# Layer 2's experts by halves of the tokens, with the router's products behind three tiles of inner rows

## What was changed

Only the stage `layer2_experts` changes, beside a memset of a buffer that is no longer needed. The rows of z are signalled by halves and turned by halves. TensorE starts the inner rows on the first half's columns, and the router's products follow three tiles of them. Statistics, variances and roots are taken for each half; the norm of the inner pieces goes to GpSimd (8 pieces), ScalarE (8 and 6) and VectorE (10). The two filler products ahead of the transposes are gone, and three of the 13 behind the last output product. The choice takes the largest logits with comparisons in place of `max` and `max_index` on the probabilities, in two parts: the logits are scaled between the statistics of two tiles, and the choice comes after VectorE's share of the norm. The last norm multiplies by its gain ahead of the root and adds into x with one operation for each tile, and GpSimd's add of the bias waits for both halves of the rows.

```diff
...
-    mine = {e: [(t, k) for t in range(T) for k in range(NE2) if (k < 2 or k == 2 and t % 2 == 1) == (e == "dve")] for e in ("dve", "act")}
+    mine = dict(pool=[(t, k) for t in range(HT) for k in (0, 1)],
+                act=[(t, k) for t in range(HT) for k in (2, 3)] + [(t, k) for t in range(HT, T) for k in ((3,) if t % 2 else (2, 3))],
+                dve=[(t, k) for t in range(HT, T) for k in ((0, 1, 2) if t % 2 else (0, 1))])
+    normed = dict(pool=pool_normed, act=act_normed, dve=dve_normed)
     jobs = [(j, c) for j in range(halves) for c in range(2 * NE2)]
 
...
         @block.tensor
         def _(pe):
-            keep_busy(nc, net, 0, 6)
-            pe.wait_ge(var_ready, 1)
-            keep_busy(nc, net, 0, 6)
-            pe.wait_ge(rows_ready, 1)
-            pe_turn_rows(nc, net, z, (6, 7), turned)
-            pe.wait_ge(cols_ready, halves)
-            pe.wait_ge(router_ready, 2)
-            for t in range(T):
-                nc.tensor.matmul(net.ps[:, LOGITS, t * NE2:(t + 1) * NE2], zT[:, t * P:(t + 1) * P], router_g, start=True, stop=True)
-            nc.tensor.matmul(net.ps[:, LOGITS, T * NE2:(T + 1) * NE2], net.ones[:], router_b, start=True, stop=True).then_inc(logits_ready, 1)
-            for t in range(T):
+            def hidden(t):
                 if t >= 3:
                     pe.wait_ge(hid_copied, t - 2)
                 for half in range(2):
                     last = nc.tensor.matmul(net.ps[:, 2 * (t % 3) + half, :], zT[:, t * P:(t + 1) * P],
                                             net.w2f["in"][:, half * BANK:(half + 1) * BANK], start=True, stop=True)
                 last.then_inc(hid_in, 1)
-            pe.wait_ge(hid_copied, T)
-            keep_busy(nc, net, 7, 2)
+            keep_busy(nc, net, 0, 6)
+            pe.wait_ge(var_ready, 1)
+            keep_busy(nc, net, 0, 6)
+            for j in range(halves):
+                pe.wait_ge(rows_ready, j + 1)
+                pe_turn_rows(nc, net, z, (6 + j,), turned, (j,))
+            pe.wait_ge(cols_ready, 1)
+            for t in range(3):
+                hidden(t)
+            pe.wait_ge(cols_ready, halves)
+            pe.wait_ge(router_ready, 2)
+            for t in range(T):
+                nc.tensor.matmul(net.ps[:, LOGITS, t * NE2:(t + 1) * NE2], zT[:, t * P:(t + 1) * P], router_g, start=True, stop=True)
+            nc.tensor.matmul(net.ps[:, LOGITS, T * NE2:(T + 1) * NE2], net.ones[:], router_b, start=True, stop=True).then_inc(logits_ready, 1)
+            for t in range(3, T):
+                hidden(t)
             for i in range(len(jobs) + 4):
                 if i < len(jobs):
                     j, c = jobs[i]
+                    if i == 0:
+                        pe.wait_ge(hid_copied, T - 1)
+                    if i == 2:
+                        pe.wait_ge(hid_copied, T)
                     if i >= 3:
                         pe.wait_ge(hid_ready, i - 2)
-                    for t in range(4 * j, 4 * j + 4):
-                        for engine, normed in (("dve", dve_normed), ("act", act_normed)):
+                    for t in range(HT * j, HT * j + HT):
+                        for engine in mine:
                             if (t, c // 2) in mine[engine]:
-                                pe.wait_ge(normed, mine[engine].index((t, c // 2)) + 1)
+                                pe.wait_ge(normed[engine], mine[engine].index((t, c // 2)) + 1)
                         last = nc.tensor.transpose(net.ps[:, i % 3, (t % 4) * P:(t % 4 + 1) * P], hid[:, t, c * P:(c + 1) * P], net.ident[:])
                     last.then_inc(hid_turned, 1)
                 if i >= 4 and i % 2 == 1:
@@ -2155,13 +2137,13 @@
                     pe.wait_ge(hid_ready, 2 * n + 2)
                     if n >= 3:
                         pe.wait_ge(summed, n - 2)
-                    for t in range(4):
+                    for t in range(HT):
                         for c in range(2):
                             last = nc.tensor.matmul(net.ps[:, 3 + n % 3, t * P:(t + 1) * P],
-                                                    hidT[:, 2 * e + c, (4 * j + t) * P:(4 * j + t + 1) * P],
+                                                    hidT[:, 2 * e + c, (HT * j + t) * P:(HT * j + t + 1) * P],
                                                     net.w2f["out"][:, 2 * e + c, :], start=c == 0, stop=c == 1)
                     last.then_inc(out_ready, 1)
-            keep_busy(nc, net, 7, 13)
+            keep_busy(nc, net, 7, 10)
 
         @block.scalar
...
@@ -2173,77 +2155,146 @@
             for j in range(halves):
                 act.wait_ge(turned, j + 1)
                 nc.scalar.copy(zT[:, j * BANK:(j + 1) * BANK], net.ps[:, 6 + j, :]).then_inc(cols_ready, 1)
+
+            def copy_hidden(t):
+                act.wait_ge(hid_in, t + 1)
+                nc.scalar.copy(hid[:, t, :], net.ps[:, 2 * (t % 3):2 * (t % 3) + 2, :].rearrange("p b n -> p (b n)")).then_inc(hid_copied, 1)
+
+            def seeds(j):
+                act_rsqrt_seed(nc, act, link, net, HT * NE2, var_ready, 3 + j, seed_ready, HT * NE2 * j)
+
+            def normalise(cuts):
+                for t, e in cuts:
+                    i = t * NE2 + e
+                    act.wait_ge(rstd_ready, t // HT + 1)
+                    nc.scalar.activation(cut(t, e), cut(t, e), ACT.Identity, scale=net.rstd[:, i:i + 1],
+                                         bias=net.shift[:, i:i + 1]).then_inc(act_normed, 1)
+            first, second = ([(t, e) for t, e in mine["act"] if t // HT == j] for j in range(halves))
+            for t in range(5):
+                copy_hidden(t)
             act.wait_ge(exp_in, 1)
             e2 = net.small["e"][:, :, 0:NE2]
             nc.scalar.activation(e2, e2, ACT.Exp).then_inc(exp_out, 1)
-            for t in range(T):
-                act.wait_ge(hid_in, t + 1)
-                nc.scalar.copy(hid[:, t, :], net.ps[:, 2 * (t % 3):2 * (t % 3) + 2, :].rearrange("p b n -> p (b n)")).then_inc(hid_copied, 1)
-            act_rsqrt_seed(nc, act, link, net, T * NE2, var_ready, 3, seed_ready)
-            act.wait_ge(rstd_ready, 1)
-
-            def normalise(ts):
-                for t, e in mine["act"]:
-                    if t in ts:
-                        i = t * NE2 + e
-                        nc.scalar.activation(cut(t, e), cut(t, e), ACT.Identity, scale=net.rstd[:, i:i + 1],
-                                             bias=net.shift[:, i:i + 1]).then_inc(act_normed, 1)
-            normalise(range(0, HT))
+            seeds(0)
+            copy_hidden(5)
+            normalise(first[0:2])
+            copy_hidden(6)
+            normalise(first[2:4])
+            copy_hidden(7)
+            normalise(first[4:])
+            seeds(1)
             for i, (j, c) in enumerate(jobs):
-                if i == 6:
-                    normalise(range(HT, T))
+                if i == 4:
+                    normalise(second)
                 act.wait_ge(hid_turned, i + 1)
                 nc.scalar.activation(hidT[:, c, j * BANK:(j + 1) * BANK], net.ps[:, i % 3, :], ACT.Relu,
                                      scale=net.col("L2_ln_g", c), bias=net.col("L2_ln_b", c)).then_inc(hid_ready, 1)
                 if j == 1 and c == 4:
-                    act_rsqrt_seed(nc, act, link, net, HT, var_ready, 4, seed_ready)
-            act_rsqrt_seed(nc, act, link, net, HT, var_ready, 5, seed_ready)
+                    act_rsqrt_seed(nc, act, link, net, HT, var_ready, 5, seed_ready)
+            act_rsqrt_seed(nc, act, link, net, HT, var_ready, 6, seed_ready)
 
         @block.gpsimd
         def _(pool):
-            pool.wait_ge(rows_ready, 1)
+            pool.wait_ge(rows_ready, halves)
             nc.gpsimd.tensor_tensor(net.x_all, net.x_all, net.row("L2_on_b", 0).unsqueeze(1).to_broadcast([P, T, D]),
                                     ALU.add).then_inc(biased, 1)
+            pool.wait_ge(rstd_ready, 1)
+            for t, e in mine["pool"]:
+                i = t * NE2 + e
+                nc.gpsimd.tensor_scalar(cut(t, e), cut(t, e), net.rstd[:, i:i + 1], net.shift[:, i:i + 1], ALU.mult, ALU.add).then_inc(pool_normed, 1)
 
         @block.vector
         def _(dve):
             link = linker(dve, dve_link)
+            r = net.small
             dve_stats(nc, link, net, rows_of(net.x_all), T, 1e-5, var_ready)
             dve_rsqrt(nc, dve, link, net, T, seed_ready, 1, net.rstd[:, 0:T])
             dve_normed_var(nc, link, net, T, 1e-5, var_ready, AGAIN)
-            dve_normalise(nc, net, rows_of(z), rows_of(net.x_all), T).then_inc(rows_ready, 1)
+            for t in range(T):
+                last = nc.vector.tensor_scalar(z[:, t, :], net.x_all[:, t, :], net.mv[:, t, 0:1], net.rstd[:, t:t + 1], ALU.subtract, ALU.mult)
+                if t % HT == HT - 1:
+                    last.then_inc(rows_ready, 1)
             again = net.shift[:, 0:T]
```

(91 more changed lines are left out.)

## The computation

```python
def _L2_ffn_ref(h, router_w, rn_g, rn_b, w1, ln_g, ln_b, w2, on_g, on_b):
    ...
    h_norm = layer_norm(h, rn_g, rn_b)
    g = jax.nn.softmax(jnp.einsum('bsd,ed->bse', h_norm, router_w), axis=-1)
    top2_w, top2_idx = jax.lax.top_k(g, 2)
    top2_w = top2_w / (jnp.sum(top2_w, axis=-1, keepdims=True) + EPS_GATE)
    hid = jnp.einsum('bsd,edh->bseh', h, w1)
    hid = jax.nn.relu(layer_norm(hid, ln_g, ln_b))
    expert_out = jnp.einsum('bseh,ehd->bsed', hid, w2)
    idx = jnp.broadcast_to(top2_idx[..., None], top2_idx.shape + (D,))
    top2_out = jnp.take_along_axis(expert_out, idx, axis=-2)
    out = jnp.sum(top2_out * top2_w[..., None], axis=-2)
    return layer_norm(out, on_g, on_b)
...
    x = x + _L2_ffn_ref(_layernorm(x, axis=-1), ...)
```

## The kernel as it stood

| what | value |
|---|---|
| time, median of 3 runs (lowest to highest) | 996.24 us (994.99 to 997.51) |
| time of the profiled execution | 995.55 us |
| its span | 993.7 us |
| PE / DVE / ACT / POOL busy over the span | 89% / 64% / 58% / 35% |
| granted TensorE clock, mean | 0.957 |
| VectorE's first operation of the stage (statistics of x) | starts at 850.90 us |
| VectorE's last operation of the stage (add into x) | starts at 914.34 us, 0.69 us |
| a piece of 128 x 256 normalised on VectorE, on ScalarE | 0.33 us (6.55 / 20), 0.51 us (3.05 / 6) |
| the same kind of operation on GpSimd, in the attention (L321) | 0.53 us (534 ns) |
| a relu out of PSUM, 128 x 512, on ScalarE | 0.81 us (4.86 / 6) |
| filler products after the last output product | 908.35 to 914.13 us |

### One profiled run, no edit

One profiled execution on the slowest core, in us unless ns is written; L12 is line 12 of the kernel. 1 busy time (PEld: TensorE's weight loads), 2 busy tenths in 40 slices (PEclk: granted clock), 3 DMA queues, 4 the chain that ended last, 5 costly groups with the idle time before them and its releaser, 6 DMA issues. The chain is left out here.

```text
span 993.7 us, 20357 instructions
## 1 busy us (share of the span) xinstructions
PE 881.2 (89%) x6449; PEld 665.5 (67%) x6449; DVE 639.9 (64%) x2556; ACT 578.7 (58%) x1607; POOL 348.0 (35%) x509
## 2 busy tenths in 40 slices
PE   6999997777888888899999999999988987888796
PEld 4777775544555555667777777777757975658566
DVE  5566657557677668557577667657743668687632
ACT  5877875764777667666566656556652522272334
POOL 1334336653555544222333243343323710000035
PEclk9999998998999999999999999999988999889988
DMA  9990000000000000000000007000006741000002
GB/s 305 143 239 8 1 2 1 1 22 1 1 1 1 1 2 2 1 1 25 2 2 2 1 12 274 1 13 2 1 15 192 223 163 79 0 1 4 1 24 40
DMA packets 40414, 44.97 MB, mean 45 GB/s; under 512 B 4726, under 2 KB 33964, under 8 KB 39542
## 3 DMA queue, kind: packets, MB, share of 16 engines
q1 hardware_dynamic: 37270, 39.49, 14.6%
q0 software_dynamic: 3040, 4.19, 1.6%
HBM read 34.12 MB, written 10.31 MB: 45 GB/s over the span
## 5 line engine op out<-in xcount | busy, mean ns | idle before, releaser
L321 POOL TENSOR_SCALAR arena<-arena,recip 128x256 f32<-128x256 f32 (+3 forms) x384 | 200.5, 534 | 412.6 <-DVE recip L284 411.9
L256 ACT ACTIVATE arena<-arena,negmax 128x256 f32<-128x256 f32 (+3 forms) x384 | 208.5, 544 | 74.0 <-DVE negmax L301 73.2
L213 PE MATMUL ps<-ident,arena 128*128 128x128 f32 x960 | 152.9, 281 | 15.6 <-DVE arena L276 12.4
L213 PEld LDWEIGHTS ps<-ident,arena 128*128 128x128 f32 x960 | 113.6, 143 | 67.3 <-issue 52.7
L301 DVE CUSTOM_DVE_ANT_0 arena<-ps,kmask_all 128x512 f32<-128x512 f32 x128 | 87.4, 690 | 76.5 <-PE ps L201 74.8
L201 PE MATMUL ps<-arena 64*128 64x256 f32 (+2 forms) x768 | 99.4, 378 | 4.2 <-DVE negmax L301 3.6
L225 PE MATMUL ps<-arena 128*64 128x128 f32 (+1 forms) x1280 | 99.0, 293 | 0.0
L225 PEld LDWEIGHTS ps<-arena 128*64 128x64 f32 x1280 | 70.7, 137 | 31.5 <-issue 25.6
L276 DVE COPY arena<-ps 128x512 f32<-128x512 f32 (+1 forms) x128 | 83.5, 652 | 2.8 <-PE ps L213 2.6
L301 DVE CUSTOM_DVE_ANT_0 arena<-ps,mask 128x256 f32<-128x256 f32 x128 | 48.7, 421 | 50.3 <-PE ps L201 28.9
L201 PEld LDWEIGHTS ps<-arena 64*128 64x128 f32 x768 | 61.3, 187 | 25.0 <-issue 16.3
(11 more groups left out here) (396 smaller groups left out, 1761.8 us busy)
## 6 DMA issues: line engine op xcount, KB each, us to landing
arena<-in_fc SPq DMA_DIRECT2D x23, 256.0 KB, 2.8
slot_table<-blank SPq DMA_DIRECT2D x1, 4716.0 KB, 35.3
experts<-in_fc SPq DMA_DIRECT2D x1, 2304.0 KB, 10.3
experts<-in_proj SPq DMA_DIRECT2D x1, 2304.0 KB, 14.9
experts<-in_inter SPq DMA_DIRECT2D x1, 2048.0 KB, 10.2
experts<-in_output SPq DMA_DIRECT2D x1, 2048.0 KB, 15.6
arena<-in_L_ffn_wqkv SPq DMA_DIRECT2D x2, 768.0 KB
arena<-slot_table SPq DMA_DIRECT2D x23, 65.5 KB, 2.3
```

The lines of the kernel that those rows point to most:

```text
L213: last = nc.tensor.transpose(net.ps[:, self.turn_bank + u % 2, dst:dst + P], net.probs[:, u % 4, src:src + P], net.ident[:])
L256: nc.scalar.activation(x, x, ACT.Exp, bias=net.negmax[:, u % 4, i:i + 1], scale=-1.0, accum_out=net.sums[:, u % 4, i:i + 1]).then_inc(self ...
L321: nc.gpsimd.tensor_scalar(x, x, net.recip[:, u % 4, i:i + 1], 1.0, ALU.mult, ALU.mult).then_inc(self.normed, 1)
```

## On the chip

Faster: a run takes 0.75% less time than it did.

Over 20 runs of each, the time went from 996.25 to 987.93 us (medians); the ratio is 0.9925 with an interval of 0.991 to 0.9939, which is 7.5 us (6.1 to 9.0) of 996.25. The profiled execution took 988.06 us, its span is 986.3 us (993.7 before). A term of the tables: the first copy of an inner tile is ScalarE's first copy of inner rows out of PSUM, and the last variance is VectorE's operation that ends the statistics and lets ScalarE start the last root.

A forecast was written before the change was run, and what follows sets the result against it. Three engines, TensorE, VectorE and ScalarE, were taken to set the stage's pace in turn. Last product 3.6 us earlier and last norm 0.7 us less sum to -4.3 us: 992.0 us, range 988.5 to 996.0.

The forecast's parts named there:

- the first relu 4.6 us earlier: ScalarE's first relu near 880.5 instead of 885.13, the first half being normalised by GpSimd while later tiles are copied.
- The early inner rows: TensorE's inner rows start near 859.2, 2.6 us earlier, first tile 1.7 us less; last copy scarcely earlier, at about 877.7.
- the deduction: 1 us of the 4.6 left for TensorE waiting after four relus, at 0.50 clock; last product 3.6 us earlier.
- The last norm, forecast at 0.7 us less: The stage's last norm loses a pass, so 5.2 us becomes about 4.5.
- Rivals for slower: Strongest ways to a slower kernel, through TensorE's clock or GpSimd's pieces: 7 us lost would give 999 us; slower 0.11.
- filler products taken away ahead of the transposes: Without them TensorE stays at 0.50 far into the 14 us of output products; slower in all 0.11.
- A stretched GpSimd: GpSimd's norm pieces, put at 4.3 us, stretch while VectorE works; slower in all 0.11.

## Looking back

### Why the prediction was right in direction and too small

The forecast was 992.0 us, 4.3 us less than before; by the ratio of the runs it was 7.5 us less, and 6.50 us less in the stage itself (58.79 instead of 65.29 us, from VectorE's first statistics of x to those of the next stage). The ratio puts the time at 988.8 us, inside the range of 988.5 to 996.0 but at its edge; the median of the 20 runs, 987.93 us, lies just below it. The main cause of the gain: the first half of the inner pieces gets its root and its norm while the later tiles are still copied, so that 0.57 us instead of 4.77 us lie between the last variance and the first relu. With the roots of both halves taken behind all statistics, so that ScalarE's last three copies come ahead of them, and all else as changed, the stage took 63.79 us instead of 58.79, and 5.00 of its 6.50 us of gain were gone; the time's ratio went from 0.9925 (0.991 to 0.9939) to 0.9989 (0.9961 to 1.0017). Part of the 5.00 us is likely to come from pieces shared out for roots by halves: with both roots at the end 6.11 us lay between the last variance and the first relu, against 4.77 in the kernel before.

- That mechanism was in the forecast: the first relu 4.6 us earlier by normalising the first half on GpSimd and ScalarE during the copies. It came 5.25 us earlier. GpSimd's eight pieces took 4.30 us, as forecast from its operations elsewhere in the kernel, and were not stretched by VectorE's work.
- The early inner rows were forecast with 2.6 us plus 1.7 us of clock. By the trace the first product came 2.72 us earlier and the first copy 4.18 us. But I counted this as scarcely a gain at the last copy, and did not say what it is for: the first statistics start 5.30 us earlier, and 4.25 us of that pay for what now stands between the tiles: waits for copies behind the router's products, the logits and the first half's root. With the router's products back in front of the inner rows, in an execution that began the stage at 0.53 of the clock like the kernel before, the stage took 63.28 us, so that 4.49 of the 6.50 us were gone, too; in another, which began it at 1.00, it took 59.54 us and only 0.75 us were gone. The timed ratio, 0.995 (0.9919 to 0.998), doesn't separate that kernel from the changed one.
- The step that failed is the deduction: I took 1 us off because TensorE would wait for ScalarE's second part after four relus and would again run at half the clock there. It did run at 0.50 between 882.5 and 885 us, but the kernel before had paid for that as well, from 882.5 to 888 us. The stretch from the first relu to the end of the last output product became 0.30 us shorter (23.08 instead of 23.38) instead of 1 us longer. The 0.30 us may be luck: over the seven profiled executions of the changed kernel and its edits the stretch took 23.08 to 23.88 us. In none was it the 1 us longer.
- The last norm, forecast at 0.7 us less, gave 0.95 us from the last product to the next stage. The terms as measured are 5.25 + 0.30 + 0.95 = 6.50 us against 4.6 - 1 + 0.7 = 4.3 forecast. The remaining 0.9 us between the two profiled spans lies outside the stage; the span without the stage took 926.9 to 928.5 us over eight profiled executions, whatever the edit, so it is not shown to be an effect of the change.
- Rivals for slower: filler products taken away ahead of the transposes did not leave TensorE at the low clock for the output products (1.00 from 885 us on). A stretched GpSimd did not occur. No run puts the fillers, the comparisons of the choice or the form of the last norm back alone.
- The choice: moving it behind the norm, into VectorE's gap ahead of the sums, was worth 2.94 us beside the other parts in one trace (with the choice right behind the logits the stage took 61.73 us, and 2.33 us of that lay ahead of the last variance; the timed ratio, 0.9935 (0.991 to 0.9961), doesn't separate it). In the kernel before it cost far less, since VectorE had nothing to do but wait until the first inner tile was copied at 866.33 us, and started the statistics at 867.56.

The parts don't add up (5.00 + 4.49 + 2.94 us taken one at a time, of 6.50 in all), because they are steps of one chain. With the router's products in front and the choice early, so that halves, three engines and the shorter last norm were left, the stage took 66.96 us, longer than the 65.29 us of the kernel before, and the timed runs were level with it (ratio 1.0008, 0.9984 to 1.0033): the first variance came 8.16 us later than in the changed kernel, and ScalarE, whose program has the first half's root ahead of the copy of tile 5, stood for 3.83 us. In this kernel the split by halves paid only with the first half's statistics early.

What GpSimd's share is worth stays open. In one trace, with its pieces on VectorE, the last variance came 1.81 us later and the stage took 2.97 us more. But the ten timed runs of that kernel gave a ratio of 0.9918 (0.9889 to 0.9947), no higher than the 0.9925 of the changed kernel.

### What to carry to other kernels

Where a norm needs statistics of all tiles before one root, take roots by halves and put the first half's norm into the copies of the second half, on engines that are free then; look first whether the first half's statistics come early enough, since an engine whose program has the root ahead of copies delays those copies (ScalarE stood for 3.83 us here). Work that runs in a wait is nearly free there and is paid for once the wait is gone (the choice, 3.6 us long, delayed the last variance by 2.33 us), so move it along with the wait. And before a cost is taken off a forecast, see whether the kernel before already pays it.

### What the runs showed of the hardware

With the router's products in front of the inner rows (18 instructions with 4 columns each, TensorE busy for 1.90 of 2.10 us), the clock was 0.50 or 0.51 for the next 1.8 us or more in the kernel before and in two of the three other profiled executions with that order, and the first inner copy was 14.4 to 14.9 us behind the stage's start; in one, which had begun the stage at 1.00 instead of 0.53, it stayed at 1.00. With three inner tiles in front of the same products it stayed at 1.00 through all inner products in all four profiled executions that have this order, though all four began the stage at 0.53. Why the clock at the stage's start differs between executions with the same instructions up to there was not tried. "TensorE: Matmul & The Clock Gate" of the Trainium skill (section "What's actually happening") says that the point at which the clock changes depends on the execution for the same kernel. The page says it of a kernel's start; the two executions of the kernel with the router in front agree for a stage's start, 1.00 and 0.53.

A VectorE product of 128 x 8 by 128 x 8 took 2.35 us beside GpSimd's add over x in both kernels, and 0.17 us alone; the statistics of a tile took 1.40 us beside GpSimd's pieces (875.17) and 1.40 without (871.01). "SBUF — State Buffer" of the Trainium skill ("Who interferes with whom") says that a VectorE operation with two inputs in SBUF contends with a GpSimd operation that reads SBUF, and that one with at most one, outside VectorE's two-port modes, doesn't; the trace agrees with both, 2.35 us and 1.40 us. VectorE's norm pieces, which read one tile and two numbers for each row, did slow down: with the roots of both halves at the end, ten of them beside GpSimd's pieces took 4.85 us, against 3.32 us in the changed kernel, where GpSimd is done before. GpSimd's eight took 4.49 us instead of 4.30. Why these pieces are slowed and the statistics are not, no run shows.
